# A gated cross-attention block on one core: the first chunk put in a new order, and W_proj transposed as fp32

## The chip, the cores and the metric

One core of one Trainium2 chip runs the kernel. The metric is device microseconds of one execution; the time before is the median of 3 runs, 185.71 us (185.54 to 186.31).

## The reference, cut to what matters

`x` has 2 batches of 1024 tokens of width 256, the context 64 tokens for each batch; 16 heads of depth 16; hidden width 1024; fp32 throughout.

```python
def fake_quant_weight(w, bits=8):
    qmax = 2.0 ** (bits - 1) - 1
    scale = jnp.max(jnp.abs(w)) / qmax
    wq = jnp.clip(jnp.round(w / scale), -qmax - 1, qmax) * scale
    return w + jax.lax.stop_gradient(wq - w)
def qat_lora_linear(x, W, b, A, B):
    return x @ fake_quant_weight(W).T + b + 2.0 * (x @ A.T) @ B.T
x = x + tanh(g_xattn) * attention(layernorm(x), ctx, mask)      # softmax over 64 keys, 16 heads, then Wo, bo
h = gelu(qat_lora_linear(layernorm(x), W_fc, b_fc, A_fc, B_fc))
x = x + tanh(g_ffn) * qat_lora_linear(h, W_proj, b_proj, A_proj, B_proj)
```

The scale of a weight is known only when all of it has been looked through for its largest magnitude. The rounded weights are whole numbers; the scale of W_fc goes into the GELU and that of W_proj into the last gain.

## The kernel before

The 2048 tokens are worked through in four chunks of 512 tokens (T = 4 tiles of 128). Each chunk goes through LN1, transposes, queries, scores, softmax, weighted values, the projection with Wo, LN2, the up product (8 blocks f of 128 hidden units) with GELU, and the down product. Every operand of a matmul has to have its contracted dimension on the partitions, so TensorE also transposes: the normed rows, the shifted scores (`transpose_shifted`, eight units u of a chunk, 4 transposes each), the weights. The feed-forward is exact to fp32: activations are split into a high and a low fp32r part, and the weights are used as whole numbers.

Each engine has its own program, written out by hand, and works through it in order; a semaphore between any two of them. The order of the work is the order of the calls in `attention_first` (chunk 0), `attention_body`, `attention_last` and `up` on TensorE, and in functions of the same names, or `feed_forward`, on the others. PSUM is eight banks of 128 x 512 fp32. `bank_sequence` is a table that says which result comes to which bank, and in which order; `claim(key)` makes TensorE wait until the result that last held that bank has been read, `wait_full` makes a reader wait until TensorE has filled it. So an order in which a bank goes from one result to the next is also a chain of waits. `scores(c, m)` claims banks 0 to 3 all at once. The down product of chunk c runs inside the attention of chunk c + 1; the scores of chunk c + 1 are computed within `up(c)`.

Chunk 0 has the work that occurs once:

- W_fc: VectorE takes its largest magnitude in two halves (`largest_wfc`, L682), TensorE spreads the maxima over the partitions (`spread_wmax`, L996), VectorE makes the scale (`weight_scale`, L693 to L700), GpSimd multiplies and rounds each half and clips it (`round_weights`, L335 and L337), ScalarE turns it into bf16 whole numbers (`unround_wfc`, L473; they lie in the buffer of LN2's result, `normed[:, 1]`), TensorE transposes them (`transpose_wfc`, L1006), ScalarE reads the bank (`read_wfcT`, L489).
- W_proj: the same with `largest_wproj` (L687), `unround_wproj` (L478, into the buffer `probsT[:, 1]`), `transpose_wproj` (L1027, 8 bf16 transposes to a bank, two banks), and one read of 128 x 1024 each on ScalarE (L496) and VectorE (L767).
- The rows of A_fc and A_proj (`transpose_a`, L1037), of B_fc (`transpose_bfc`, L1015), the values of the context (`values`, L983; `place_values` on ScalarE, L520), the keys (`keys_out` on VectorE, L675).

Names for the rest: `mask_scores` (VectorE, L721) reads a scores bank and adds the mask; `row_maxima` (VectorE, L727) and `shift` (GpSimd, L324) subtract the row maximum; `exponentials` (ScalarE, L439); `denominators` and `weighted_values` (TensorE, L1081, L1088); `log_denominators` and `guess_inverse` (ScalarE, L444, L448); `normalise` (VectorE, L733, L735, L739) makes `oT`; `project` (TensorE, L1098); `gated_attention` (VectorE, L747) adds to x; then LN2 (L656, L662, POOL L288 and L292, L668) and its transposes (L936); `x2T_hi` (ScalarE, L620) and `split_normed_low` (VectorE, L755); `lora1` (TensorE, L1112; ScalarE L632; VectorE `split_lora1`, L761); `up_high`, `up_low`, `up_lora` (TensorE, L1122, L1126, L1135); `gelu` and `hidden_high` (ScalarE, L527, L532); `hidden_low` (VectorE, L773); `down` (L1144).

Of the kernel before, what the change touches and what calls it, by code (L numbers as in the profile page):

```python
# [12 lines left out]
P = 128  # L13
# [15 lines left out]
def bank_sequence(chunks):  # L29
# [37 lines left out]
def flamingo_block(nc, x, ctx, mask, g_xattn, g_ffn, Wq, bq, Wk, bk, Wv, bv, Wo, bo,  # L67
# [30 lines left out]
    with ExitStack() as stack:  # L98
# [3 lines left out]
        def sem(name):  # L102
# [64 lines left out]
        wfc_int = normed[:, 1].rearrange("p t d -> p (t d)").bitcast(BF16).rearrange("p (f d) -> p f d", d=D)  # L167
        wproj_int = probsT[:, 1].rearrange("p j n -> p (j n)").bitcast(BF16)[:, 0:KD * F].rearrange("p (k f) -> p k f", f=F)
# [16 lines left out]
        x_half_loaded = [sem(f"x_half_loaded{half}") for half in range(2)]  # L185

# [9 lines left out]
        wproj_rounded, wproj_clipped, wproj_int_ready = (  # L196
            sem(f"wproj_{name}") for name in ("rounded", "clipped", "int_ready"))
# [36 lines left out]
        def _(sp):  # L234
# [21 lines left out]
            sp.wait_ge(wproj_int_ready, 2)  # L256
# [10 lines left out]
        def _(pool):  # L267
# [65 lines left out]
            def round_weights(n, half, w, rounded, clipped):  # L333
                pool.wait_ge(wscale_ready, n + 1)
# [15 lines left out]
            for u in range(UNITS):  # L350
                shift(0, u)
# [31 lines left out]
        def _(act):  # L383
# [226 lines left out]
            for c in range(CHUNKS):  # L610
# [13 lines left out]
                if c < LAST:  # L624
                    queries_out(c + 1, 1)
# [781 lines left out]
```

## Time and profile before

| | |
|---|---|
| median of 3 runs | 185.71 us (185.54 to 186.31) |
| the profiled execution | 185.64 us |
| its span on the core | 183.9 us |
| busy: TensorE, VectorE, ScalarE, GpSimd | 174.2, 132.2, 121.3, 80.9 us |
| chain of waits, by engine | TensorE 71%, VectorE 18%, DMA 4% |
| granted clock of TensorE | full in every slice |
| HBM | 44 GB/s over the span |

The span is the time between the first and the last instruction of the core; the execution's time has some 1.7 us around it. Times within the program are counted from the start of the span. The chain of waits is followed back from the last instruction, so that what stands on it set the end; busy time that is not on it had slack. A row that counts several instructions gives the start of the first and the busy time from there to the end of the last; where the next row of the engine starts before that end, instructions overlap, and the distance of the starts is what the group costs the engine.

### The profile page before, as it was taken

The numbers are of one execution on the slowest core, as the hardware profiler recorded it, in microseconds if no ns is written. First come the engines' busy times: TensorE is split into PE (matmuls) and PEld (weight loads), VectorE is DVE, ScalarE is ACT, GpSimd is POOL, SyncE is SP. The second block draws the span as 40 slices with busy tenths as digits, with TensorE's granted clock in tenths as the row PEclk, the third lists the DMA queues.
The fourth block names the chain that finished last, engine by engine and source line by source line (L and its number), as shares of the span: only waits on it lengthen the run. The fifth ranks groups of instructions, "written<-read, shape, count | busy, mean of one in ns | idle before, by whom it ended". The sixth has DMA issues, their size and how long they took to land.

```text
span 183.9 us, 3416 instructions
## 1 busy us (share of the span) xinstructions
PE 174.2 (95%) x1255; PEld 132.4 (72%) x1255; DVE 132.2 (72%) x282; ACT 121.3 (66%) x218; POOL 80.9 (44%) x110
## 2 busy tenths in 40 slices
PE   6999889899989999999999999999999999899993
PEld 5677634657759938957789659768789369678992
DVE  2869999963899937765999578649995387735514
ACT  2362679878999868253998874456998821369740
POOL 3529888479551880373353800680718003500000
PEclk9999999999999999999999999999999999999999
DMA  5899100000510000010000001010000000000003
GB/s 174 233 333 328 29 0 5 2 0 2 182 49 0 0 4 28 29 32 29 2 0 4 0 0 59 1 57 0 5 0 0 0 30 31 30 29 4 0 0 114
DMA packets 10026, 8.38 MB, mean 46 GB/s; under 512 B 3181, under 2 KB 9738, under 8 KB 10010
## 3 DMA queue, kind: packets, MB, share of 16 engines
q1 hardware_dynamic: 9554, 8.03, 13.6%
q8 instruction: 10, 0.16, 0.4%
q10 hardware_dynamic: 456, 0.14, 0.4%
q14 instruction: 6, 0.05, 0.1%
HBM read 6.07 MB, written 2.10 MB: 44 GB/s over the span
## 4 chain that ended last, share of the span: by engine, by line
PE 71%; DVE 18%; DMA 4%; issue 2%; ACT 1%; SPq 1%; POOL 1%; DVEq 0%; POOLq 0%
PE ps L1144 17%; PE ps L1122 9%; PE ps L1126 8%; PE ps L1098 6%; PE ps L1072 6%; PE ps L945 5%; DMA wfc_sb<-in_L_ffn_W_fc 4%; PE ps L1135 4%; PE ps L1061 4%; PE ps L1081 3%; DVE shifted L721 3%; DVE row_max L727 3%; PE ps L936 2%; PE ps L1088 2%; PE ps L1112 2%
## 5 line engine op out<-in xcount | busy, mean ns | idle before, releaser
L324 POOL TENSOR_TENSOR shifted<-shifted,row_max 128x512 f32<-128x512 f32 x32 | 32.8, 1043 | 31.6 <-DVE row_max L727 31.3
L1144 PE MATMUL ps<-wprojT,h_hi 128*128 128x288 f32 x120 | 34.1, 309 | 0.0
L1144 PE MATMUL ps<-wprojT,h_lo 128*128 128x288 f32 x120 | 32.5, 295 | 0.0
L527 ACT ACTIVATE ps<-ps,bias_cols,wscale 128x512 f32<-128x512 f32 x32 | 23.8, 745 | 5.2 <-PE ps L1135 5.2
L773 DVE TENSOR_TENSOR h_lo<-ps,h_hi 128x512 fp32r<-128x512 f32 x32 | 22.1, 689 | 6.5 <-ACT h_hi L532 6.4
L1144 PEld LDWEIGHTS ps<-wprojT,h_hi 128*128 128x128 f32 x120 | 22.6, 189 | 0.3
L1144 PEld LDWEIGHTS ps<-wprojT,h_lo 128*128 128x128 f32 x120 | 22.6, 188 | 0.2
L439 ACT ACTIVATE probsT<-ps 128x512 f32<-128x512 f32 x32 | 17.9, 596 | 6.9 <-PE ps L1072 6.6
L1122 PE MATMUL ps<-x2T_hi,wfcT 128*128 128x512 f32 x64 | 20.7, 413 | 0.7 <-DVE h_lo L773 0.7
L721 DVE TENSOR_TENSOR shifted<-ps,mask_neg 128x512 f32<-128x512 f32 x32 | 20.6, 682 | 0.1
L727 DVE TENSOR_REDUCE row_max<-shifted 128x8 f32<-128x512 f32 x32 | 20.4, 677 | 0.0
L532 ACT ACTIVATE h_hi<-ps 128x512 fp32r<-128x512 f32 x32 | 19.1, 598 | 1.0
L1126 PE MATMUL ps<-x2T_lo,wfcT 128*128 128x512 f32 x64 | 19.8, 400 | 0.0
L1072 PE MATMUL ps<-ident,shifted 128*128 128x128 f32 x128 | 17.7, 277 | 1.3 <-ACT probsT L439 1.0
L1072 PEld LDWEIGHTS ps<-ident,shifted 128*128 128x128 f32 x128 | 14.1, 140 | 5.4 <-issue 2.9
L288 POOL TENSOR_TENSOR var_eps<-moments,epsilon 128x2 f32<-128x2 f32 (+1 forms) x13 | 2.5, 196 | 33.2 <-DVE moments L662 33.2
L1098 PE MATMUL ps<-wo_sb,oT 128*128 128x256 f32 x64 | 15.1, 384 | 0.4 <-DVE oT L739 0.4
L452 ACT ACTIVATE t_rows<-ps,lora_gain 128x128 f32<-128x128 f32 x15 | 5.5, 369 | 14.1 <-PE ps L1144 14.1
L1122 PEld LDWEIGHTS ps<-x2T_hi,wfcT 128*128 128x128 f32 x64 | 11.3, 188 | 4.8 <-DVE h_lo L773 1.1
L945 PE MATMUL ps<-xnT,wq_sb 128*128 128x512 f32 x28 | 13.4, 599 | 0.7 <-ACT xnT L409 0.7
L1126 PEld LDWEIGHTS ps<-x2T_lo,wfcT 128*128 128x128 f32 x64 | 11.8, 188 | 2.9
L1098 PEld LDWEIGHTS ps<-wo_sb,oT 128*128 128x128 f32 x64 | 11.7, 190 | 2.7 <-DVE oT L739 1.3
(158 smaller groups left out, 329.4 us busy)
## 6 DMA issues: line engine op xcount, KB each, us to landing
wfc_sb<-in_L_ffn_W_fc SPq DMA_DIRECT2D x2, 512.0 KB, 7.6
wproj_sb<-in_L_ffn_W_proj SPq DMA_DIRECT2D x1, 1024.0 KB, 8.8
wproj_sb<-in_x SPq DMA_DIRECT2D x2, 512.0 KB, 5.2
out<-x_front SPq DMA_DIRECT2D x8, 128.0 KB, 1.7
out<-wproj_sb SPq DMA_DIRECT2D x8, 128.0 KB, 1.7
x_front<-in_x SPq DMA_DIRECT2D x2, 256.0 KB, 3.5
x_front<-in_x SPq DMA_DIRECT2D x1, 512.0 KB, 7.2
wk_sb<-in_L_xattn_Wk SPq DMA_DIRECT2D x1, 256.0 KB, 4.1
```

What stands on the lines that cost most here:

```text
L324: nc.gpsimd.tensor_tensor(scores, scores, row_max[:, u].unsqueeze(2).broadcast_to([P, HH, KC]), ALU.subtract)\
L527: nc.scalar.activation(bank(key), bank(key), ACT.Gelu, bias=bfc_cols[:, f:f + 1], scale=wscale[:, 0:1])\
L532: nc.scalar.activation(h_hi[:, f], bank(("up", c, f)), ACT.Copy).then_inc(h_hi_ready, 1)
L721: nc.vector.tensor_tensor(shifted[:, u], bank(key).rearrange("p (t j k) -> p t j k", t=T, j=2), mask_neg[:, tiles].unsqueeze(2).broadcast_ ...
L727: nc.vector.tensor_reduce(row_max[:, u], shifted[:, u].rearrange("p t j k -> p (t j) k"), AX_X, ALU.max)\
L773: nc.vector.tensor_tensor(h_lo[:, f], bank(key), h_hi[:, f].bitcast(F32), ALU.subtract)\
L945: last = nc.tensor.matmul(dst, wq_sb[:, k, m * P:(m + 1) * P], xnT[:, k], start=(k == 0), stop=(k == KD - 1))
L1072: last = nc.tensor.transpose(dst[:, t * P:(t + 1) * P], shifted[:, u, t].rearrange("p j k -> p (j k)"), ident[:])
L1098: last = nc.tensor.matmul(dst[:, t % 2 * D:(t % 2 + 1) * D], oT[:, m, t * P:(t + 1) * P], wo_sb[:, m], start=(m == 0 and t % 2 == 0), stop ...
L1122: nc.tensor.matmul(dst, wfcT[:, k, f * P:(f + 1) * P], x2T_hi[:, k], start=(k == 0), stop=False)
L1126: nc.tensor.matmul(bank(("up", c, f)), wfcT[:, k, f * P:(f + 1) * P], x2T_lo[:, k], start=False, stop=False)
L1144: last = nc.tensor.matmul(dst[:, 0:DOWN], h[:, f, t * P:(t + 1) * P], wprojT[:, f], start=(f == 0 and n == 0), stop=(f == FC - 1 and n == ...
```

## The change

The DMA queue of SyncE brings x of chunk 1 (in two halves) and Wv, bv ahead of W_fc and bo. VectorE takes the LN1 statistics of chunk 1 before the first scores, and puts `keys_out(1)` behind the first unit of scores; W_fc's maxima and scale stand between the two `normalise` calls; `low_a`, W_proj's maxima and its scale move behind LN2. ScalarE normalises chunk 1 before the first exponentials, and places the values behind the first of them. GpSimd adds bo behind the shifts, and splits B_fc ahead of rounding W_fc. TensorE transposes the shifted units 6 and 7 ahead of `weighted_values(0, 0)`, A behind the attention, and does the transposes of x of chunk 1, of B_fc and both halves of chunk 1's queries before LN2. The whole numbers of W_fc get a buffer of their own. W_proj is rounded with an added -ROUNDER in place of the lower clip, and its fp32 whole numbers are transposed directly: four banks of 4 transposes, each read once (128 x 512), with no pass on ScalarE in between.

```diff
-    order += scores(0, 0) + [(("q", 0, 1), 5), ("v", 4)] + scores(0, 1) + [("aT", 7)] + shifts(0, range(8))
-    order += [(("wmaxT", 0), 4)] + values(0, 0) + values(0, 1)
-    order += [(("wmaxT", 1), 4), (("wfcT", 0), 5), (("wfcT", 1), 6)]
+    order += scores(0, 0) + [(("q", 0, 1), 5), ("v", 4)] + scores(0, 1) + shifts(0, range(8))
+    order += [(("den", 0, 0), 0), (("o", 0, 0), 1), (("wmaxT", 0), 4), (("den", 0, 1), 2), (("o", 0, 1), 7), ("aT", 3)]
...
-                order += [(("wprojT", n), n) for n in range(2)]
+                order += [(("wprojT", n), n) for n in range(4)]
...
@@ sync: DMA queue
-            sp.dma_start(wfc_halves[0], wfc_rows[0]).then_inc(wfc_loaded[0], 16)
-            sp.dma_start(bo_gated[:], bo.partition_broadcast(P)).then_inc(bo_loaded, 16)
-            sp.dma_start(wfc_halves[1], wfc_rows[1]).then_inc(wfc_loaded[1], 16)
+            for half in range(2):
+                sp.dma_start(x_sb[1][:, 2 * half:2 * half + 2], x_chunks[1][:, 2 * half:2 * half + 2])\
+                    .then_inc(next_half_loaded[half], 16)
             sp.dma_start(wv_sb[:], Wv.rearrange("(k p) n -> p k n", p=P)).then_inc(v_loaded, 16)
             sp.dma_start(bv_row[:], bv.rearrange("(k p) -> k p", p=D)).then_inc(bv_loaded, 16)
-            sp.dma_start(x_sb[1], x_chunks[1]).then_inc(x_loaded[1], 16)
+            for half in range(2):
+                sp.dma_start(wfc_halves[half], wfc_rows[half]).then_inc(wfc_loaded[half], 16)
+            sp.dma_start(bo_gated[:], bo.partition_broadcast(P)).then_inc(bo_loaded, 16)
...
-            sp.wait_ge(wproj_int_ready, 2)
+            for n in range(4):
+                wait_full(sp, ("wprojT", n))
             for c in range(2, CHUNKS):
                 sp.dma_start(x_sb[c], x_chunks[c]).then_inc(x_loaded[c], 16)
@@ gpsimd
+            def round_wproj(half):
+                w = wproj_halves[half]
+                pool.wait_ge(wscale_ready, 2)
+                nc.gpsimd.tensor_scalar(w, w, wscale_inv[:, 1:2], ROUNDER, ALU.mult, ALU.add).then_inc(wproj_rounded, 1)
+                pool.wait_ge(wproj_rounded, half + 1)
+                nc.gpsimd.tensor_scalar(w, w, ROUNDER + QMAX, -ROUNDER, ALU.min, ALU.add).then_inc(wproj_int_ready, 1)
...
+            inverse_deviation(0, slice(0, T), 3)
+            mean_offsets(1)
+            for u in range(UNITS):
+                shift(0, u)
             pool.wait_ge(rows_gated, 1)
             pool.wait_ge(normed_ready[0], T)
             add_rows(0, bo_gated, x_bo_ready)
-            for u in range(UNITS):
-                shift(0, u)
-            for half in range(2):
-                round_weights(0, half, wfc_halves[half], wfc_rounded, wfc_clipped)
-            inverse_deviation(0, slice(0, T), 3)
-            mean_offsets(1)
             bfc_split()
+            round_wfc(0)
+            round_wfc(1)
@@ scalar, attention_first
-            gate_row(bo_gated, 0)
             queries_out(0, 1)
+            normalise_input(1, range(T))
...
                 exponentials(0, 0)
+                place_values()
                 exponentials(0, 1)
-                place_values()
...
+                gate_row(bo_gated, 0)
                 log_denominators(0, 0)
...
+                spread_a()
+                normed_transposed(1)
+                read_bfcT(0)
+                read_bfcT(1)
+                unround_wfc(0)
+                gate_row(bproj_gated, 1)
                 unround_wfc(1)
+                queries_out(1, 0)
                 read_wfcT(0)
...
+                queries_out(1, 1)
@@ vector, feed_forward
                 if c == 0:
-                    nc.vector.tensor_scalar(ffn_gain[:], wscale[:, 1:2], gates_tanh[:, 1:2], None, ALU.mult)
+                    low_a()
+                    largest_wproj(0)
...
                 split_normed_low(c)
+                if c == 0:
+                    largest_wproj(1)
...
                 split_lora1(c)
+                if c == 0:
+                    weight_scale(1)
+                    nc.vector.tensor_scalar(ffn_gain[:], wscale[:, 1:2], gates_tanh[:, 1:2], None, ALU.mult)
...
-                    if c == 0 and f == 0:
-                        read_second_wprojT()
+                    if c == 0 and f in (2, 3):
+                        read_wprojT(2 * (f - 2) + 1)
@@ tensor, transpose_wproj and up
-                dst = claim(key).bitcast(BF16)
-                for c in range(FC // 2):
-                    f = n * FC // 2 + c
+                dst = claim(key)
+                for c in range(2):
                     for k in range(KD):
                         last = nc.tensor.transpose(dst[:, c * D + k * P:c * D + (k + 1) * P],
-                                                   wproj_int[:, k, f * P:(f + 1) * P], ident_bf[:])
+                                                   wproj_sb[:, k, (2 * n + c) * P:(2 * n + c + 1) * P], ident[:])
...
+                if c == 0:
+                    spread_wmax(1)
                 for f in range(EARLY):
                     up_low(c, f)
...
-                    if c == 0 and f == 3:
-                        transpose_wproj(1)
-                    if c < LAST and f == (4 if c else 5):
+                    if c == 0 and f in (3, 4):
+                        transpose_wproj(2 * (f - 3))
+                        transpose_wproj(2 * (f - 3) + 1)
+                    if c < LAST and f == (4 if c else 6):
                         scores(c + 1, 1)
```

How the instructions stand, in three places. VectorE from the keys to the first two calls of `normalise` (`shifted` are the masked scores, `row_max` their maxima, `wmax` the maxima of a weight); before:

```order
L675 SCALAR_TENSOR_TENSOR k_blocks<-ps,bias_cols,pair_rows 128x128 x2
L682 TENSOR_REDUCE wmax<-wfc_sb 128x1
L675 SCALAR_TENSOR_TENSOR k_blocks<-ps,bias_cols,pair_rows 128x128 x2
L721 TENSOR_TENSOR shifted<-ps,mask_neg 128x512 x4
L727 TENSOR_REDUCE row_max<-shifted 128x8 x4
L721 TENSOR_TENSOR shifted<-ps,mask_neg 128x512 x4
L727 TENSOR_REDUCE row_max<-shifted 128x8 x4
L682 TENSOR_REDUCE wmax<-wfc_sb 128x1
L687 TENSOR_REDUCE wmax<-wproj_sb 128x1
```

and of the change:

```order
L679 SCALAR_TENSOR_TENSOR k_blocks<-ps,bias_cols,pair_rows 128x128 x2
L660 BN_STATS stats<-x_front 128x6 x4
L666 BN_AGGR moments<-stats 128x2 x4
L725 TENSOR_TENSOR shifted<-ps,mask_neg 128x512
L731 TENSOR_REDUCE row_max<-shifted 128x8
L679 SCALAR_TENSOR_TENSOR k_blocks<-ps,bias_cols,pair_rows 128x128 x2
L725 TENSOR_TENSOR shifted<-ps,mask_neg 128x512 x3
L731 TENSOR_REDUCE row_max<-shifted 128x8 x3
L725 TENSOR_TENSOR shifted<-ps,mask_neg 128x512
L731 TENSOR_REDUCE row_max<-shifted 128x8
```

The wait for W_fc ahead of the second keys has gone, the statistics of chunk 1 stand there, and units 4 to 7 now come mask, maximum, mask, maximum.

TensorE around LN2's transposes of chunk 0 (`ps<-ident,normed`), before:

```order
L936 MATMUL ps<-ident,normed 128x128 x8
L1015 MATMUL ps<-ident,bfc_parts 128x128 x8
L945 MATMUL ps<-xnT,wq_sb 128x512 x2
L1122 MATMUL ps<-x2T_hi,wfcT 128x512 x4
L1112 MATMUL ps<-x2T_hi,afcT 128x512 x2
L1112 MATMUL ps<-x2T_lo,afcT 128x512 x2
```

and of the change:

```order
L1024 MATMUL ps<-ident,bfc_parts 128x128 x8
L1106 MATMUL ps<-wo_sb,oT 128x256 x4
L954 MATMUL ps<-xnT,wq_sb 128x512 x2
L1015 MATMUL ps<-ident_bf,wfc_int 128x128 x8
L954 MATMUL ps<-xnT,wq_sb 128x512 x2
L1015 MATMUL ps<-ident_bf,wfc_int 128x128 x8
L945 MATMUL ps<-ident,normed 128x128 x8
L1130 MATMUL ps<-x2T_hi,wfcT 128x512 x4
```

B_fc's transposes and the second half of chunk 1's queries stood between LN2's transposes and the first up product, and now stand ahead of them: nothing is left between.

VectorE behind the low parts of LN2's result in chunk 0 (`t` is the low-rank product, `h_lo` the low part of the hidden values), of the change:

```order
L691 TENSOR_REDUCE wmax<-wproj_sb 128x1
L765 SCALAR_TENSOR_TENSOR t<-ps,lora_gain,t 64x512
L697 TENSOR_REDUCE wmax_all<-ps 128x1
L699 TENSOR_SCALAR wscale<-wmax_all 128x1
L702 RECIPROCAL wscale_inv<-wscale 128x1
L704 TENSOR_SCALAR lora_gain<-wscale_inv 128x1
L895 TENSOR_SCALAR ffn_gain<-wscale,gates_tanh 128x1
L725 TENSOR_TENSOR shifted<-ps,mask_neg 128x512 x4
L777 TENSOR_TENSOR h_lo<-ps,h_hi 128x512
```

Before, the masking of chunk 1's scores followed the row of `t` directly; W_proj's second maximum and its scale now stand around that row.

## Rows read from the trace of the kernel before

**Rows 1.** The page: busy us and share of the span of each engine

```profile
PE 174.2 (95%) x1255; PEld 132.4 (72%) x1255; DVE 132.2 (72%) x282; ACT 121.3 (66%) x218; POOL 80.9 (44%) x110
```

**Rows 2.** The chain of waits, in order: start us, us, what

```profile
3.34 7.43 DMA wfc_sb<-in_L_ffn_W_fc
...
39.33 0.87 PE ps L1015 x8
40.20 1.72 PE ps L945 x4
...
43.77 1.10 PE ps L1061 x32
44.87 1.13 PE ps L1126 x4
...
46.46 0.46 PE ps L1027 x8
...
56.73 2.13 PE ps L1144 x16
...
70.64 3.45 PE ps L1098 x16
...
95.76 2.13 PE ps L1144 x16
```

**Rows 3.** Timeline of VectorE: start us, us, line, shapes, count, idle before

```profile
12.45 2.47 DVE L721 TENSOR_TENSOR shifted<-ps,mask_neg 128x512 f32<-128x512 f32 x4
14.84 2.46 DVE L727 TENSOR_REDUCE row_max<-shifted 128x8 f32<-128x512 f32 x4
...
33.59 0.75 DVE L747 SCALAR_TENSOR_TENSOR x_front<-ps,gates_tanh,x_front 128x512 f32<-128x512 f32 x1
...
38.10 0.74 DVE L668 TENSOR_SCALAR normed<-x_front,moments,rstd 128x256 f32<-128x256 f32 x2 [0.26 <-POOL rstd L292]
...
45.31 2.48 DVE L721 TENSOR_TENSOR shifted<-ps,mask_neg 128x512 f32<-128x512 f32 x4
...
49.80 1.23 DVE L767 CAST wprojT<-ps 128x1024 fp32r<-128x1024 bf16 x1 [0.35 <-PE ps L1027]
```

**Rows 4.** Timeline of ScalarE in chunk 0

```profile
19.47 0.60 ACT L439 ACTIVATE probsT<-ps 128x512 f32<-128x512 f32 x1 [1.48 <-PE ps L1072]
19.96 1.15 ACT L520 ACTIVATE v_blocks<-ps 64x128 f32<-64x128 f32 x4
...
25.36 0.63 ACT L448 ACTIVATE den_guess<-den_ln 128x512 f32<-128x512 f32 x1
26.15 1.09 ACT L439 ACTIVATE probsT<-ps 128x512 f32<-128x512 f32 x2 [0.16 <-PE ps L1072]
```

**Rows 5.** Timeline of GpSimd: rounding half of W_fc

```profile
25.14 1.13 POOL L335 TENSOR_SCALAR wfc_sb<-wfc_sb,wscale_inv 128x1024 f32<-128x1024 f32 x1 [0.73 <-DVE wscale_inv L698]
26.35 1.04 POOL L337 TENSOR_SCALAR wfc_sb<-wfc_sb 128x1024 f32<-128x1024 f32 x1
```

**Rows 6.** Timeline of TensorE in chunk 0

```profile
11.10 1.17 PE L1061 MATMUL ps<-k_blocks,qT 32*128 32x128 f32 x32
...
19.51 0.64 PE L1037 MATMUL ps<-ident,aproj_sb 16*128 16x16 f32 x8
...
27.29 1.06 PE L1081 MATMUL ps<-probsT,pair_ones 128*32 128x512 f32 x8 [0.74 <-ACT probsT L439]
28.29 0.43 PE L996 MATMUL ps<-ident,wmax 128*128 128x128 f32 x2
28.65 1.06 PE L1088 MATMUL ps<-probsT,v_blocks 128*32 128x512 f32 x8
...
51.68 0.74 PE L1122 MATMUL ps<-x2T_hi,wfcT 128*128 128x512 f32 x2 [0.70 <-DVE h_lo L773]
...
56.57 0.29 PE L1144 MATMUL ps<-wprojT,h_hi 128*128 128x288 f32 x1
```

**Rows 7.** Windows: us, busy of PE, PEld, DVE, ACT, POOL, PEclk, DMA, GB/s

```profile
21.00:24.00 3.00, 2.08 (x16) 1.18 (x18) 3.00 (x4) 2.31 (x5) 3.00 (x4) 1.00 0.00 0
```

More of the change, by code:

```diff
@@ L48, in bank_sequence @@
             order += [(("down", c - 1, t), DOWN_BANKS[t]) for t in range(4)]
-        order += [(("proj", c, pair), pair) for pair in range(2)]
-        if c + 1 < chunks:
+            order += [(("proj", c, pair), pair) for pair in range(2)]
+        if 0 < c < chunks - 1:
             order += [(("xT", c + 1, k), INPUT_BANKS[k]) for k in range(2)] + [(("q", c + 1, m), 2 + m) for m in range(2)]
-        if c == 0:
-            order += [(("bfcT", 0), 5), (("bfcT", 1), 6)]
         up_banks = UP_BANKS if c + 1 < chunks else LAST_UP_BANKS
-        order += [(("x2T", c, k), k) for k in range(2)] + [(("up", c, f), up_banks[f]) for f in range(2)]
+        order += [(("x2T", c, k), k) for k in range(2)]
+        order += [(("up", c, f), up_banks[f]) for f in range(2)]
         order += [(("lora1", c), 5 if c + 1 < chunks else 2)] + [(("up", c, f), up_banks[f]) for f in range(2, 8)]
@@ L185, in flamingo_block @@
         x_half_loaded = [sem(f"x_half_loaded{half}") for half in range(2)]
+        next_half_loaded = [sem(f"next_half_loaded{half}") for half in range(2)]
         idents_zeroed, consts_ready, pair_ones_ready = sem("idents_zeroed"), sem("consts_ready"), sem("pair_ones_ready")
@@ L367, in _ @@
                 if c == 0:
-                    pool.wait_ge(normed_ready[1], T)
-                    for half in range(2):
-                        round_weights(1, half, wproj_halves[half], wproj_rounded, wproj_clipped)
+                    round_wproj(0)
+                    round_wproj(1)
                     bproj_split()
@@ L812, in _ @@
             keys_out(0)
-            largest_wfc(0)
-            keys_out(1)
+            for half in range(2):
+                dve.wait_ge(next_half_loaded[half], 16)
+                layernorm_stats(0, 1, (2 * half, 2 * half + 1))
+            layernorm_moments(0, range(T), 4)
             dve.wait_ge(mask_ready, 1)
             def attention_first():
-                for m in range(KD):
-                    for u in range(m * PAIRS, (m + 1) * PAIRS):
-                        mask_scores(0, u)
-                    for u in range(m * PAIRS, (m + 1) * PAIRS):
-                        row_maxima(0, u)
+                mask_scores(0, 0)
+                row_maxima(0, 0)
+                keys_out(1)
+                for u in range(1, PAIRS):
+                    mask_scores(0, u)
+                for u in range(1, PAIRS):
+                    row_maxima(0, u)
+                for u in range(PAIRS, UNITS):
+                    mask_scores(0, u)
+                    row_maxima(0, u)
+                largest_wfc(0)
                 largest_wfc(1)
-                largest_wproj(0)
+                normalise(0, 0)
                 weight_scale(0)
-                largest_wproj(1)
-                normalise(0, 0)
-                dve.wait_ge(x_loaded[1], 16)
-                layernorm_stats(0, 1, range(T))
-                layernorm_moments(0, range(T), 3)
                 normalise(0, 1)
-                low_a()
-                weight_scale(1)
             def attention_start(c):
@@ L844, in attention_body @@
                 layernorm_stats(0, c + 1, range(T))
-                layernorm_moments(0, range(T), c + 3)
+                layernorm_moments(0, range(T), c + 4)
                 t2_low(c - 1, 0)
```

92 lines of the change are left out of this document (38 added, 54 removed).

## The prediction

> **What bounds the kernel now.** I read the page first, then the chain of waits, then each engine's timeline up to 60 us. On the page TensorE is busy for 95% of the span [rows 1]. The chain says where it is not the bound: up to LN2's transposes, near 38.5 us, it lies almost wholly on VectorE, and begins with a DMA of W_fc that ends at 10.77, for which VectorE waits and behind which the second keys stand [rows 2]. From there on it is almost all TensorE. The down product of chunk 0 starts at 56.73, that of chunk 1 at 95.76 [rows 2]: 39.03 us a chunk. Nothing in that period is touched, so the question is how much earlier than at 56.57 [rows 6] TensorE can begin `down(0, 0, 0)`. What is won there stays won, if nobody else becomes late.
>
> **The head, on VectorE.** The wait for W_fc and its maximum go from in front of the masks [rows 2]. In their place stand four statistics of x and their moments, 1.7 us together. x's two halves take the place of W_fc's first half in the queue and are together as large, so I let them land by 10.8; two statistics are done by then, and VectorE is free at 12.0. But the scores are full only at 12.27 [rows 6], so the first mask begins at 12.33, where it began at 12.45 [rows 3]: 7.43 us of DMA on the chain turn out to be worth 0.12. Now the losses. `keys_out(1)`, about 0.5, stands behind unit 0. Four masks in a row start 0.60 apart (12.45 to 14.84), and the last ends 0.68 after its start (2.47 less three times 0.60) [rows 3]; a maximum right behind its own mask has to wait for that end, so 5 units lose 0.11 each, 0.55. The second half of the scores needs all four banks read, so it starts at 16.1, a microsecond later. The eighth maximum ends at 23.1 where it was 22.06.
>
> **The attention, on ScalarE and TensorE.** ScalarE normalises chunk 1 in time that was idle. TensorE ends the values at 19.4 (16.1, 1.17 of scores, 0.5 of transposes, 1.6 of values), the four placings cost 1.15 and some 0.1 more [rows 4], so exponential 1 starts at 20.7 where it started at 19.47 [rows 4]. From there banks 5 and 6 are handed to and fro: transposes to exponential 0.69, exponential 0.60, hand-over 0.05 to 0.15. That gives exponentials 3 and 5 at 22.1 and 23.5; then `gate_row`, 0.5, the logarithm at 24.5 and its inverse, 0.63 each [rows 4], up to 25.8, and exponentials 6 and 7 at 25.7 and 26.2, the last done at 26.8. Before it was done at 27.24 (26.15 + 1.09) [rows 4] and released the denominators at 27.29 [rows 6]. Now these start at 26.85, no `spread_wmax(1)` (28.29 to 28.65) stands behind them, and TensorE is through with `weighted_values(0, 1)` at 28.65. Before, they began only then and took 1.0 more [rows 6]: 1.0 us won.
>
> **TensorE to the end of LN2's transposes.** From 28.65 I find it always supplied: A's ten small transposes 0.72 (eight are 0.64 [rows 6]), x 0.87 as B_fc, the first half of project 1.72 (half of 3.45), B_fc 0.87, the second half 1.72, queries twice 1.72 [rows 2] with W_fc's transposes twice 0.46 (as eight bf16 ones of W_proj [rows 2]), LN2's transposes 0.87: 11.1, so 39.8. The others keep up, just. GpSimd, with bo and B_fc first, clips W_fc's second half by 33.6 (four passes of 1.13 and 1.04 with their gaps, 4.6 [rows 5], from 29.0); TensorE wants it at 38.4. VectorE has `oT` at 31.4 but must wait for the second half of project, which stands behind B_fc: `gated_attention` starts at 33.9 (before, 33.59), and the normed rows end 5.25 later, as from 33.59 to 38.84 [rows 3], at 39.15. So LN2 as such comes 0.3 **later**.
>
> **From LN2 to the scores of chunk 1.** Before, 0.87 and 1.72 us lay between those transposes and the up product [rows 2], and covered the copies of the high part. They are done earlier now, but the cover is gone: TensorE waits 0.7 for ScalarE's first copy (one of 128 x 512 is 0.60 [rows 4], and two hand-overs) and 0.27 for its second. VectorE has `low_a` and one maximum of W_proj (together 1.8) in front of the low parts, which end at 42.2; the last of `lora1` wait 0.2 for them. Scores start at 42.65, before 43.77 [rows 2]: **1.1 us won**, the most at any place.
>
> **The rest of the up product, where it is given back.** TensorE: scores 1.10, `spread_wmax` 0.36, low parts and lora 1.59 (44.87 to 46.46) [rows 2], the blocks f at 1.15 to 1.23. W_proj's transposes are 16 in fp32 and not 16 in bf16: eight in fp32 took 0.87, eight in bf16 0.46 [rows 2], so 0.82 more, all on the path. Up to `scores(1, 1)`, now behind f = 6, that is 10.7, so 53.3. VectorE: `split_lora1` lets the next in at 44.25, then the scale 0.91 and gain 0.17, four masks 2.40, three pairs of low part and maximum 3.58, a read of 128 x 512 (half of 1.23 [rows 3], 0.62), a pair 1.19, and the read that frees bank 3, 0.68 to its end: 53.8. `scores(1, 1)` needs that bank. So TensorE waits 0.5, scores and f = 7 follow (2.3), and `down` starts at 56.2. Against 56.57 [rows 6] **0.37 us are won**. VectorE's masks start at 45.33, as they did (45.31 [rows 3]): the scale took what `lora1` gave. The wait of 0.70 before f = 5 [rows 6] goes, and one of 0.5 before the scores comes. The two passes taken from ScalarE are worth nothing: TensorE doesn't wait for it there. GpSimd's four passes for W_proj (4.6 again [rows 5]) end at 49.75, 0.2 before TensorE wants the second half. x of chunks 2 and 3 is loaded from 50.9 on, 4 us later than before, and wanted near 60: hidden.
>
> **The sum.** The profiled execution took 185.64 and would take 185.27; the median of the runs lies 0.07 higher, so **185.3**. A measurement of this kernel can tell about 0.5% (0.93 us) from no change, and this is less.
>
> **Bounds.** Nothing in the trace shows banks 5 and 6 changing hands right behind the values. If the exponentials run at their own 0.55 (1.09 for two [rows 4]), TensorE is through 0.8 earlier: 184.5. If every one of three pairs waits for a transposing of its own, 0.69 each, it is 2.1 later: 187.3. I take the middle, as two in a row are what the rows show for the last pair.
>
> **Rivals.**
> 1. *The supply is better than I work out* (0.27). The 0.8 of the bounds, and 0.4 of the wait for bank 3: 184.1. For it: VectorE sheds 2.24 us of maxima, `low_a` and a scale before LN2, and it was the bound there. Against it: TensorE is full from 28.65 in my sum, and VectorE's shed work comes back behind LN2.
> 2. *Slower: ScalarE's queue in the first attention* (0.12). Place: `place_values` ahead of exponential 1, behind values that come late since the second scores wait for four masks. Price: if two of the three pairs lose a transposing, `weighted_values(0, 1)` ends 1.4 later, and as TensorE has no gap behind it, all of it passes through: 186.7. From 0.37 us on it turns the change into a loss.
> 3. *TensorE's clock* (0.04). The granted clock was full even where TensorE was busy for only 2.08 of 3 us [rows 7], and the new order has such stretches, transposes mainly, from 18 to 27 us. At the lower level the 3.45 us of project [rows 2] that follow would take 6.9: 188.7. The Trainium skill (TensorE: Matmul & The Clock Gate, Part 4: PE-mode transpose) says that transposing doesn't count as activity for the clock the way a matmul does; by that rule a run of transposes speaks against this change, and the clock would fall to 1.2 GHz. The trace gives it little support: 21 to 24 us holds mainly transposes, at 1.00 [rows 7].
> 4. That the change doesn't do what it says has no chance of its own: the order shows every piece moved.
>
> **How the numbers follow.** My own case has 0.57, and from 184.5 to 186.1. The range takes in rival 1 by 184.0 and reaches 186.5; outside are the clock, most of rival 2, and a gain larger than I can see, 0.2 together. Faster by over 0.5%: rival 1 and a little of my case, 0.29. Slower by over 0.5%: half of rival 2, the clock, a tail of mine, 0.12. Within: 0.59.
>
> **What would show it.** Right: first mask near 12.3, eighth maximum ending near 23.1, last exponential of chunk 0 ending at 26.8; TensorE without a gap from 28.6 to 39.8; scores of chunk 1 at 42.65; TensorE waiting for VectorE's read of W_proj before `scores(1, 1)`; `down` at 56.2, and 39.0 from there to the next chunk's. Wrong: denominators waiting for an exponential beyond 27.5, a clock below 1.00, x's halves landing beyond 11.3, or `down` starting outside 55.7 to 56.9.

## The result, and the profile after

| | before | after |
|---|---|---|
| median, same chip | 185.62 us (4 runs) | 191.82 us (4 runs, 190.38 to 192.01) |
| ratio, 95% interval | | 1.0299 [1.0261, 1.0338] |
| profiled execution, its span | 185.64, 183.9 us | 191.85, 190.1 us |
| `down(0, 0, 0)` starts | 56.57 [rows 6] | 62.62 |

The change makes the kernel 3.0% slower. I had forecast 185.3 us and no change that can be told; the measured time lies 5.3 us beyond the end of my range. Of the four executions of the change, one took 190.38 us, with a mean granted clock of 1.000; the other three took 191.79 to 192.01, at 0.982 to 0.991. The page after, with the granted clock's slices and the chain by engine; [rows 1] is the row of before that answers to the first:

```profile
PE 175.9 (93%) x1255; PEld 134.1 (71%) x1255; DVE 133.0 (70%) x283; ACT 120.0 (63%) x217; POOL 86.0 (45%) x110
...
PEclk9999999999997999999999999999999999999999
...
PE 77%; DVE 9%; POOL 7%; ACT 2%; DMA 2%; issue 1%; DVEq 0%
```

GpSimd, which hardly stood on the chain before, has 7% of it, and one slice in forty has a lower clock. In the chain of waits (start us, us, what) the two passes that matter (L349) stand with nothing between them but the other half's multiply pass (L347):

```profile
46.84 3.64 POOL wproj_sb L349
50.49 1.12 POOL wproj_sb L347
51.68 3.64 POOL wproj_sb L349
...
62.79 2.12 PE ps L1152 x16
...
101.89 2.12 PE ps L1152 x16
```

From one down product to the next it is 39.10 us, where it was 39.03 [rows 2]: nearly all of the loss is there before 62.8 us. GpSimd's timeline (start us, us, line, shapes, idle before) shows the clip of one half of W_fc and then both halves of W_proj:

```profile
30.38 1.04 POOL L341 TENSOR_SCALAR wfc_sb<-wfc_sb 128x1024 f32<-128x1024 f32 x1
...
45.63 1.14 POOL L347 TENSOR_SCALAR wproj_sb<-wproj_sb,wscale_inv 128x1024 f32<-128x1024 f32 x1 [7.00 <-DVE wscale_inv L702]
46.84 3.64 POOL L349 TENSOR_SCALAR wproj_sb<-wproj_sb 128x1024 f32<-128x1024 f32 x1
...
51.68 3.63 POOL L349 TENSOR_SCALAR wproj_sb<-wproj_sb 128x1024 f32<-128x1024 f32 x1
```

L341 and L349 have the same shapes, types and engine. L341 clips (min, max) in 1.04 us; L349 clips and takes the rounder away (min, add) in 3.64. TensorE's timeline shows what that does:

```profile
26.96 1.06 PE L1089 MATMUL ps<-probsT,pair_ones 128*32 128x512 f32 x8
...
28.81 0.29 PE L1045 MATMUL ps<-ident,afc_sb 16*128 16x16 f32 x2
...
40.89 1.36 PE L1130 MATMUL ps<-x2T_hi,wfcT 128*128 128x512 f32 x4 [0.67 <-ACT x2T_hi L628]
...
43.09 1.17 PE L1069 MATMUL ps<-k_blocks,qT 32*128 32x128 f32 x32
...
47.95 0.39 PE L1143 MATMUL ps<-t,bfcT 128*128 128x512 f32 x1
50.54 1.09 PE L1035 MATMUL ps<-ident,wproj_sb 128*128 128x128 f32 x8 [2.20 <-POOL wproj_sb L349]
...
52.41 0.40 PE L1143 MATMUL ps<-t,bfcT 128*128 128x512 f32 x1
55.36 1.15 PE L1035 MATMUL ps<-ident,wproj_sb 128*128 128x128 f32 x8 [2.55 <-POOL wproj_sb L349]
56.21 1.16 PE L1130 MATMUL ps<-x2T_hi,wfcT 128*128 128x512 f32 x2
57.16 1.06 PE L1134 MATMUL ps<-x2T_lo,wfcT 128*128 128x512 f32 x2
...
62.62 0.29 PE L1152 MATMUL ps<-wprojT,h_hi 128*128 128x288 f32 x1
```

There are two waits for GpSimd. Behind the second, two products of 128 x 512 take 1.16 us, where two of the same kind take 0.74 in [rows 6], and the next two take 1.06. The windows (us; busy of PE, PEld, DVE, ACT, POOL; PEclk; DMA share; GB/s) say why:

```profile
21.00:24.00 3.00, 2.14 (x18) 1.41 (x20) 2.93 (x5) 2.36 (x5) 2.64 (x3) 1.00 0.00 0
...
48.00:51.00 3.00, 0.80 (x6) 0.46 (x5) 3.00 (x6) 2.94 (x5) 3.00 (x2) 1.00 0.00 0
51.00:54.00 3.00, 1.81 (x11) 1.23 (x9) 2.58 (x5) 1.75 (x4) 2.92 (x2) 1.00 0.00 0
54.00:57.00 3.00, 1.64 (x10) 1.55 (x11) 0.45 (x1) 0.82 (x2) 2.92 (x6) 0.88 0.00 0
57.00:60.00 3.00, 3.00 (x9) 2.27 (x8) 0.83 (x2) 1.28 (x2) 3.00 (x4) 0.55 0.73 243
```

TensorE was busy for 4.25 of the 9 us from 48 to 57, and then ran at nearly the lower of its two levels (1.2 GHz) from 57 to 60, at 0.55 of the higher one. From 60 us on the clock is 1.00 again. VectorE's timeline, last, for the steps of the prediction:

```profile
12.40 0.69 DVE L725 TENSOR_TENSOR shifted<-ps,mask_neg 128x512 f32<-128x512 f32 x1 [0.37 <-PE ps L1069]
...
22.48 0.69 DVE L731 TENSOR_REDUCE row_max<-shifted 128x8 f32<-128x512 f32 x1
...
34.21 0.75 DVE L751 SCALAR_TENSOR_TENSOR x_front<-ps,gates_tanh,x_front 128x512 f32<-128x512 f32 x1 [2.75 <-PE ps L1106]
...
45.74 2.47 DVE L725 TENSOR_TENSOR shifted<-ps,mask_neg 128x512 f32<-128x512 f32 x4
```

**The account.** The times are starts of TensorE's rows. My forecast had `down` at 56.2. Up to the scores of chunk 1 the real schedule is 0.44 later than mine (43.09 for 42.65). TensorE stands still from 48.18 (47.95 and the 0.23 that one `up_lora` costs) to 50.54, 2.36 us, and from 52.64 (52.41 and 0.23) to 55.36, 2.72 us. The forecast wait of 0.5 before `scores(1, 1)` isn't there. And the low clock costs 1.52, which the third experiment measures. 56.2 + 0.44 + 5.08 - 0.5 + 1.52 = 62.74, measured 62.62.

### The profile page after: what moved, and what is told of

It reads as the page before. It is cut to its first block, busy times and chain, and to the rows that moved or that the text cites. A ratio compares the mean times of both kernels' runs of the same rounds, so it can differ in the third digit from the quotient of the medians.

```text
span 190.1 us, 3419 instructions
## 1 busy us (share of the span) xinstructions
PE 175.9 (93%) x1255; PEld 134.1 (71%) x1255; DVE 133.0 (70%) x283; ACT 120.0 (63%) x217; POOL 86.0 (45%) x110
## 4 chain that ended last, share of the span: by engine, by line
PE 77%; DVE 9%; POOL 7%; ACT 2%; DMA 2%; issue 1%; DVEq 0%
PE ps L1152 16%; PE ps L1130 8%; PE ps L1106 7%; PE ps L1134 7%; PE ps L1080 6%; PE ps L954 5%; POOL wproj_sb L349 4%; PE ps L1089 4%; PE ps L1069 3%; PE ps L1143 3%; PE ps L1096 3%; PE ps L945 3%; DVE row_max L731 2%; DVE shifted L725 2%; PE ps L1120 2%; DMA x_front<-in_x 2%
## 5 line engine op out<-in xcount | busy, mean ns | idle before, releaser
L1130 PE MATMUL ps<-x2T_hi,wfcT 128*128 128x512 f32 x64 | 21.3, 423 | 0.7 <-ACT x2T_hi L628 0.7
L1134 PE MATMUL ps<-x2T_lo,wfcT 128*128 128x512 f32 x64 | 20.4, 410 | 0.0
L1130 PEld LDWEIGHTS ps<-x2T_hi,wfcT 128*128 128x128 f32 x64 | 11.8, 196 | 4.4 <-issue 1.5
L1134 PEld LDWEIGHTS ps<-x2T_lo,wfcT 128*128 128x128 f32 x64 | 12.4, 197 | 3.0
```

Source lines behind the costliest of these rows:

```text
L1130: nc.tensor.matmul(dst, wfcT[:, k, f * P:(f + 1) * P], x2T_hi[:, k], start=(k == 0), stop=False)
L1134: nc.tensor.matmul(bank(("up", c, f)), wfcT[:, k, f * P:(f + 1) * P], x2T_lo[:, k], start=False, stop=False)
```

## Experiments

Three explanations of the 3.64 us were open. **Theory A**: it belongs to the pair of operations, min and then add. **Theory B**: it belongs to the size of the constants (ROUNDER is near 12.6 million), which a pass over numbers near them might work through slowly. **Theory C**: it belongs to the place, beside VectorE's masks, which might hold GpSimd up. Beside these stood the question how much of the loss is the wait and how much TensorE's clock.

**add_min.** The change, with the two operations of the second pass exchanged.

```diff
-nc.gpsimd.tensor_scalar(w, w, ROUNDER + QMAX, -ROUNDER, ALU.min, ALU.add)
+nc.gpsimd.tensor_scalar(w, w, -ROUNDER, QMAX, ALU.add, ALU.min)
```

> The changed kernel with one edit: GpSimd's second pass over W_proj is written as (add -ROUNDER, min QMAX) and no longer (min ROUNDER + QMAX, add -ROUNDER); the numbers are the same. Theory A (the pass is slow because of its pair of operations, min followed by add; 3.64 us where the clip of W_fc takes 1.04): the pass takes 1.0 to 1.2 us, TensorE does not wait for it, the clock stays full, down starts at 56.2 to 56.9, and the time is 185.3 to 186.0, a ratio of 0.998 to 1.002 to the kernel before. Theory B (it is slow because of the large constant or because a rounder of 1.26e7 is subtracted): 3.6 us again and 191.8. Theory C (GpSimd is held up by VectorE and ScalarE, which are busy in that stretch): 3.6 us again.

190.85 us, ratio 1.028 [1.0231, 1.0328]. The pass is as slow as before, so A in its narrow form, that only this order is slow, falls; `down` starts at 63.24 in this profiled execution.

```profile
47.35 3.65 POOL L349 TENSOR_SCALAR wproj_sb<-wproj_sb 128x1024 f32<-128x1024 f32 x1
```

**old_order_min_add.** The order, the bf16 path and all else of the kernel before; only W_proj's second pass is (min, add), and ScalarE's pass copies without its bias.

```diff
+if n:
+    nc.gpsimd.tensor_scalar(w, w, ROUNDER + QMAX, -ROUNDER, ALU.min, ALU.add).then_inc(clipped, 1)
+    return
...
-nc.scalar.activation(wproj_int[...], wproj_halves[n], ACT.Copy, bias=-ROUNDER)
+nc.scalar.activation(wproj_int[...], wproj_halves[n], ACT.Copy)
```

> The kernel before, with its order and its bf16 transposes, in which only GpSimd's clip of W_proj is the changed kernel's (min, add), and ScalarE's pass a plain copy. Theory A: each of the two passes takes 3.6 us where it took 1.04, so the second half is whole numbers 5.2 us later, at 48.8 and not at 43.6; TensorE waits for the first half at 46.3 for about 1 us and for the second at 49.2 for about 2; 187.5 to 190. Theories B and C: B as A; C about 1.04 to 2 us a pass, since VectorE is mostly idle from 40 to 44.5, and a time within 0.5% of the kernel before.

189.13 us, ratio 1.0176 [1.013, 1.0222]: this one instruction form costs the old kernel 1.8%, with nothing moved. I had expected TensorE to wait ahead of W_proj's transposes. It doesn't: ScalarE, whose pass comes in between, waits 1.18 and 1.88 us for the two halves, and its later work reaches the others late; TensorE waits 1.23 and 0.87 us behind the second transposes. GpSimd and VectorE beside it:

```profile
40.97 3.64 POOL L338 TENSOR_SCALAR wproj_sb<-wproj_sb 128x1024 f32<-128x1024 f32 x1
...
45.80 3.63 POOL L338 TENSOR_SCALAR wproj_sb<-wproj_sb 128x1024 f32<-128x1024 f32 x1
```

```profile
40.70 1.29 DVE L758 TENSOR_TENSOR x2T_lo<-ps,x2T_hi 128x512 fp32r<-128x512 f32 x2 [0.93 <-ACT x2T_hi L623]
46.31 0.76 DVE L764 SCALAR_TENSOR_TENSOR t<-ps,lora_gain,t 64x512 fp32r<-64x512 f32 x1 [4.32 <-ACT t L635]
```

VectorE is idle from 41.99 to 46.31, while the first pass runs from 40.97 to 44.61. It takes 3.64, as long as the second (3.63), which runs beside the masks (47.10 to 49.58): theory C falls. The Trainium skill (SBUF — State Buffer, Who interferes with whom) says that VectorE and GpSimd get in each other's way only over a shared pair of ports, when VectorE reads two operands from SBUF or runs in a two-port mode; the masks read PSUM and one operand of SBUF, and by that they should not disturb GpSimd: the runs agree.

**idle_fill.** The change, with the slow pass kept, and 36 and 42 idle products of 128 x 128 bf16 on TensorE in the two places where it waits. Nobody reads them.

```diff
-pe.wait_ge(wproj_int_ready, n // 2 + 1)
 key = ("wprojT", n)
 dst = claim(key)
+if n % 2 == 0:
+    for _ in range(36 if n == 0 else 42):
+        nc.tensor.matmul(dst[:, 0:P], ident_bf[:], ident_bf[:], start=True, stop=True)
+pe.wait_ge(wproj_int_ready, n // 2 + 1)
```

> The changed kernel with its slow passes kept, in which TensorE, while it waits for the halves of W_proj, computes 36 and 42 bf16 products of 128 columns that nobody reads, in the bank that the transposes then fill. If the clock's fall to 0.88 and 0.55 between 54 and 60 us costs something of its own: the clock stays at 1.00 there, and the time is 1 to 2 us below the changed kernel's 191.8, at 190 to 191. If the fall is only a symptom: 191.8 again.

190.43 us, ratio 1.0244 [1.0208, 1.028]; span 188.6 against the change's 190.1. Windows, and TensorE's timeline:

```profile
54.00:57.00 3.00, 2.82 (x34) 2.51 (x30) 0.51 (x1) 0.83 (x2) 2.92 (x6) 1.00 0.00 0
57.00:60.00 3.00, 3.00 (x41) 2.28 (x40) 0.87 (x3) 2.27 (x4) 3.00 (x4) 1.00 0.76 247
```

```profile
55.36 1.09 PE L1038 MATMUL ps<-ident,wproj_sb 128*128 128x128 f32 x8 [0.18 <-POOL wproj_sb L349]
...
61.10 0.30 PE L1155 MATMUL ps<-wprojT,h_hi 128*128 128x288 f32 x1
```

Both kernels begin the second group of transposes at 55.36; `down` follows 5.74 us later here and 7.26 in the change. So the clock is 1.52 us of the loss between these two traces, and it fell because TensorE stood still. Over whole executions the size is less sure. The intervals of this kernel and of the change, 1.0299 [1.0261, 1.0338], overlap, and four of the six executions of add_min, on the same chip as this run, took 190.31 to 191.24 with granted clocks of 0.987 and 0.988, beside 190.39 to 191.23 here. The Trainium skill (TensorE: Matmul & The Clock Gate, HAM oscillation — how this bites in real kernels) tells of a kernel whose TensorE waits for data between bursts and begins each burst at the lower level. The two traces agree with it for the second wait, 0.55 behind it when it is empty and 1.00 when it is filled, but not for the first: behind 2.36 empty us the change has 1.00 from 51 to 54.

**pairs** and **pairs_short.** A series of passes over the dead buffer of W_fc at the end of GpSimd's program, one after another, each with another pair of operations (p, q below, with the constants a and b): 128 x 1024 fp32 behind the program of add_min, and 128 x 512 behind that of mult_add (below). They are extra work, so their own times say nothing.

```diff
+pool.wait_ge(pair_timed, i)
+nc.gpsimd.tensor_scalar(w, w, a, b, ALU.p, ALU.q).then_inc(pair_timed, 1)
```

> As add_min, and behind GpSimd's last work, where it is idle, eleven passes over half of W_fc (128 x 1024 fp32, dead by then), each with another pair of operations or constants; they add nothing to the output. Theory A: (mult, add), (min, max) 1.0 to 1.15 us, (min, add) 3.6 us with either size of constant. Theory B: every pass with ROUNDER is slow or none, and (min 2.0, add 1.0) is fast. The pairs (add, min), (max, add), (min, mult), (add, add), (min, min) show whether it is the second operation, the first, or the pair.

> As mult_add, and behind GpSimd's last work ten passes over a quarter of W_fc (128 x 512 fp32), each with another pair of operations. From the eleven passes of pairs only (mult, add) and (min, max) were fast. If just these two pairs are: (mult, add) 0.62 us, all others 1.8 to 1.9. If a multiplication first is what counts: (mult, mult), (mult, subtract), (mult, max), (mult, min) are fast too. If a pair is symmetric: (max, min) is fast.

Four rows of the first and three of the second, in the order of the program; L394 is (mult 1, add ROUNDER), L396 (min, max), L404 (mult 1, add -1), L406 (min 2, add 1); L395 (mult, add), L397 (max, min), L399 (mult, mult):

```profile
164.77 1.06 POOL L394 TENSOR_SCALAR wfc_sb<-wfc_sb 128x1024 f32<-128x1024 f32 x1
165.91 1.04 POOL L396 TENSOR_SCALAR wfc_sb<-wfc_sb 128x1024 f32<-128x1024 f32 x1
...
178.20 1.05 POOL L404 TENSOR_SCALAR wfc_sb<-wfc_sb 128x1024 f32<-128x1024 f32 x1
179.33 3.64 POOL L406 TENSOR_SCALAR wfc_sb<-wfc_sb 128x1024 f32<-128x1024 f32 x1
```

```profile
160.46 0.63 POOL L395 TENSOR_SCALAR wfc_sb<-wfc_sb 128x512 f32<-128x512 f32 x1
161.17 1.94 POOL L397 TENSOR_SCALAR wfc_sb<-wfc_sb 128x512 f32<-128x512 f32 x1
163.19 0.62 POOL L399 TENSOR_SCALAR wfc_sb<-wfc_sb 128x512 f32<-128x512 f32 x1
```

| pair | 128 x 1024 | 128 x 512 |
|---|---|---|
| (mult, add) | 1.05 to 1.06 | 0.63 |
| (min, max) | 1.04 | |
| (mult, mult), (add, mult) | | 0.62 |
| (min, add), (add, min), (max, add), (min, mult), (add, add), (min, min) | 3.63 to 3.64 | |
| (max, min), (mult, subtract), (subtract, mult), (mult, max), (mult, min), (max, max), (subtract, add) | | 1.92 to 1.94 |

(min 2, add 1) is as slow as (min, add) with ROUNDER, and (mult 1, add ROUNDER) as fast as (mult 1, add -1): theory B falls. What is left is A in a wide form: of 17 pairs, four are fast and all others are slow, and the order within a pair matters: (min, max) is fast and (max, min) slow. From the two sizes a fast pass takes (1.05 - 0.63) / 512 = 0.8 ns for each element of a row, and a slow one (3.64 - 1.94) / 512 = 3.3 ns, if the slow pairs of both sizes are one group; no slow pair was timed at both. Why just these four, no run shows. The Trainium skill (GPSIMD Engine Reference, 4.1 Engine selection) compares GpSimd with VectorE and calls its operations of one input roughly line-rate; the fast pairs agree (1.05 us for 1024 elements, where VectorE's 128 x 512 rows start 0.60 apart), the slow ones take 3.5 times that, and there the measurement decides.

**mult_add.** The change with its second pass in a fast pair. It leaves out the upper clip at 127, besides the lower one, which the change leaves out already.

```diff
-nc.gpsimd.tensor_scalar(w, w, ROUNDER + QMAX, -ROUNDER, ALU.min, ALU.add)
+nc.gpsimd.tensor_scalar(w, w, 1.0, -ROUNDER, ALU.mult, ALU.add)
```

> The changed kernel with GpSimd's second pass over W_proj as (mult 1.0, add -ROUNDER); it leaves out the clip at 127, which cannot bind since the scale is the largest magnitude over 127. Theory A (the pair of operations is the whole cause of the loss, the order of the first chunk is not): the pass takes 1.05 us, the wait of TensorE for GpSimd goes, the clock stays at 1.00, VectorE's read of the fourth bank ends at 54.2, down starts at 56.4 to 56.8, and the time is 185.3 to 186.0, a ratio of 0.998 to 1.002. Theory D (the new order itself costs something beside the pass): above 186.5.

185.97 us, ratio 0.9997 [0.997, 1.0025]. Its profiled execution took 187.01 us and is already 1.2 late at the scores of chunk 1, so distances in it count and not positions. GpSimd, then TensorE, and last, from the trace of before, the scores of chunk 1:

```profile
48.04 1.06 POOL L349 TENSOR_SCALAR wproj_sb<-wproj_sb 128x1024 f32<-128x1024 f32 x1
```

```profile
44.29 1.17 PE L1069 MATMUL ps<-k_blocks,qT 32*128 32x128 f32 x32
...
55.52 1.17 PE L1069 MATMUL ps<-k_blocks,qT 32*128 32x128 f32 x32 [0.69 <-DVE wprojT L771]
...
57.89 0.29 PE L1152 MATMUL ps<-wprojT,h_hi 128*128 128x288 f32 x1
```

```profile
43.70 1.17 PE L1061 MATMUL ps<-k_blocks,qT 32*128 32x128 f32 x32
```

No wait for GpSimd is left, the 3% are gone, and the wait forecast before `scores(1, 1)` is there: 0.69, forecast 0.5. So the slow pair is the whole loss that can be told. What the rest of the change wins by the scores of chunk 1 is 0.61 us (43.70 before, 43.09 in the change), where I had forecast 1.1. It is given back before `down`: from the scores to `down` it is 13.60 us here and was 12.87 before.

**old_order_fp32.** What the fp32 transposes cost alone: the order of before, W_proj through four banks in fp32, without ScalarE's pass, with (mult, add) and so without the clip at 127.

```diff
-dst = claim(key).bitcast(BF16)
+dst = claim(key)
...
-                               wproj_int[:, k, f * P:(f + 1) * P], ident_bf[:])
+                               wproj_sb[:, k, (2 * n + c) * P:(2 * n + c + 1) * P], ident[:])
...
 if c == 0 and f == 3:
-    transpose_wproj(1)
+    transpose_wproj(2)
+    transpose_wproj(3)
```

> The kernel before, in its order, with W_proj transposed as fp32 whole numbers through four banks and no pass on ScalarE (GpSimd's second pass as mult_add). TensorE's transposes take 1.74 us and no longer 0.93, all on its path: if nothing else moves, 0.8 us longer, 186.2 to 186.7. If ScalarE's two passes (1.05 each) were what TensorE waited for before f = 5: no change, 185.4 to 186.0.

187.51 us, ratio 1.0065 [1.0036, 1.0094]. By the ratio it is 1.2 us longer than before, where I had expected 0.8:

```profile
54.28 1.17 PE L1061 MATMUL ps<-k_blocks,qT 32*128 32x128 f32 x32 [1.52 <-DVE wprojT L768]
...
57.82 0.29 PE L1144 MATMUL ps<-wprojT,h_hi 128*128 128x288 f32 x1
```

`down` starts at 57.82, 1.25 later than in [rows 6]. Two groups of eight transposes take 0.83 and 0.79, 0.7 more than twice the 0.46 of the bf16 ones [rows 2]. The wait of 0.70 before f = 5 [rows 6] is gone, and the second scores wait 1.52 for VectorE's second read of W_proj. Against this kernel mult_add, which has the same second pass, is 0.7% faster (0.9997 to 1.0065), some 1.3 us. Not all of that need be the order of the first chunk: the change also puts the second scores behind f = 6, and not f = 5, and reads W_proj at other places, and that wait depends on both. The new order with the bf16 path, and the old order with these places, weren't tried.

**early_scale.** mult_add, with W_proj's maxima in VectorE's wait for `project` (2.75 us in the rows above), its spread ahead of the queries of chunk 1, and its scale ahead of the low parts. The masks of chunk 1 no longer stand behind them. The table of banks changes with it.

```diff
 normalise(0, 1)
+largest_wproj(0)
+largest_wproj(1)
...
-largest_wproj(0)
+weight_scale(1)
...
-    largest_wproj(1)
...
-    weight_scale(1)
...
+spread_wmax(1)
 queries(1, 0)
```

> As mult_add, but VectorE takes both maxima of W_proj behind the second normalise, where it waited 2.75 us for the projection, TensorE spreads them ahead of chunk 1's queries, and the scale is made before the low parts. If VectorE's queue behind LN2 is what gives back the gain (my step on the rest of the up product): masks of chunk 1 start at 44.7 and not at 45.7, TensorE waits no more for the fourth bank before scores(1, 1), down starts at 55.5 to 55.8, and the time is 184.5 to 184.9. If TensorE is the bound there anyway: within 0.3 us of mult_add.

185.30 us, ratio 0.9959 [0.9934, 0.9985]; I had expected 184.5 to 184.9. The scores of chunk 1 start at 43.41 in its trace, `scores(1, 1)` at 53.84 and `down` at 56.21, which I had expected at 55.5 to 55.8. From the scores to `down` it is 12.80 us, 0.8 less than in mult_add. VectorE can't begin the masks before `t` is done, for which it waits 1.87 us, so of the microsecond taken from in front of them 0.8 comes through.

**early_scale_cover.** Besides, the transposes of W_fc's second half go behind LN2's, to cover ScalarE's first copy.

```diff
-    transpose_wfc(1)
...
 transpose_normed("x2T", 1, c, range(2, T))
+if c == 0:
+    transpose_wfc(1)
```

> As early_scale, with the transposes of W_fc's second half moved behind those of LN2's result, into TensorE's wait of 0.67 us for the first high copy. If that wait is real idle time on the path: 0.3 to 0.5 us below early_scale, 184.1 to 184.5. If the copies of the wfcT bank then come too late for f = 4: no gain.

184.94 us, ratio 0.9929 [0.9903, 0.9955]; I had expected 184.1 to 184.5. The interval overlaps that of early_scale, so the times alone don't show that the cover gains anything. The wait that the change opened by leaving nothing between LN2's transposes and the up product is 0.22 where it was 0.67:

```profile
41.54 1.36 PE L1129 MATMUL ps<-x2T_hi,wfcT 128*128 128x512 f32 x4 [0.22 <-ACT x2T_hi L628]
```

The last two runs put a clip at 127 back into this kernel. **early_cover_min_add** has the change's own slow pass (the diff of mult_add, undone):

> The kernel of early_scale_cover with the change's own second pass (min, add) put back, so that nothing of the computation is left out. If only the pass's own 3.64 us counts, and only where TensorE waits for it: from the multiply pass at 41.8 (early_scale_cover) the first half is ready at 46.7, wanted at 48.7, no wait; the second is ready at 51.5, wanted at 50.7, a wait of 0.8, which takes in the 0.2 that TensorE waits for VectorE before scores(1,1). Down 0.6 to 0.8 later than with the short pass, clock 1.00 throughout, 185.5 to 185.8. The rival, that a long pass on GpSimd disturbs the others (or delays x and the shifts behind it, which now end near 57), gives waits for shifted beyond 58.7 and 186.5 or more.

185.64 us, ratio 0.9968 [0.9951, 0.9985]. GpSimd, then TensorE:

```profile
42.26 3.64 POOL L349 TENSOR_SCALAR wproj_sb<-wproj_sb 128x1024 f32<-128x1024 f32 x1
```

```profile
50.77 1.09 PE L1034 MATMUL ps<-ident,wproj_sb 128*128 128x128 f32 x8 [0.65 <-POOL wproj_sb L349]
```

The same two slow passes that cost 3.0% where the scale came at 45.5 cost 0.3% where it comes 4.6 us earlier (0.9968 beside the 0.9941 of the next run, the two intervals just overlapping). In this trace TensorE doesn't wait for the first half at all and waits 0.65 for the second, and its granted clock is 1.00 in every window around them. **early_cover_three** does the second pass in two, both of a fast pair, and has both clips, the lower one too:

```diff
-pool.wait_ge(wproj_rounded, half + 1)
+pool.wait_ge(wproj_rounded, 2 * half + 1)
+nc.gpsimd.tensor_scalar(w, w, ROUNDER + QMAX, ROUNDER - QMAX - 1, ALU.min, ALU.max).then_inc(wproj_rounded, 1)
+pool.wait_ge(wproj_rounded, 2 * half + 2)
 nc.gpsimd.tensor_scalar(w, w, 1.0, -ROUNDER, ALU.mult, ALU.add).then_inc(wproj_int_ready, 1)
```

> The kernel of early_scale_cover with three passes over each half of W_proj: multiply and round, both clips (min, max), and the rounder taken away as (mult 1.0, add), so that the whole computation is there. Each pass is of a pair that was short (1.12, 1.04, 1.05): 3.4 us a half with gaps; halves ready at 45.2 and 48.6, wanted at 48.7 and 50.7. No wait on TensorE, same as early_scale_cover: 184.8 to 185.2, ratio 0.992 to 0.996. If three passes cost more than their rows say, the second half is late and the ratio is above 0.998.

184.92 us, ratio 0.9941 [0.9922, 0.9961]:

```profile
42.07 1.04 POOL L349 TENSOR_SCALAR wproj_sb<-wproj_sb 128x1024 f32<-128x1024 f32 x1
43.19 1.05 POOL L351 TENSOR_SCALAR wproj_sb<-wproj_sb 128x1024 f32<-128x1024 f32 x1
```

Two fast passes, 2.2 us with their gap, do more than the slow one does in 3.64, and TensorE waits for neither half. This version is 0.6% below the kernel before, measured on the same chip, and leaves nothing out. The gain is small, but the interval lies below 1. The change was not measured beside it; at 1.0299 of the kernel before it is far above both.

## Why the prediction was wrong

**The step that failed** stands in the part on the rest of the up product: GpSimd's four passes for W_proj were "4.6 again [rows 5]" and so ready 0.2 before TensorE wants the second half. [Rows 5] hold a (mult, add) and a (min, max). The change's second pass is a (min, add), which the trace of before doesn't contain, and I priced it by a row of the same engine, shape and number of operations. I should have treated it as not shown and bounded it from both sides. The slack at hand was 0.3 us for the first half and 0.2 for the second: with 1.04 in place of 3.64, 46.84 + 1.04 = 47.88 is ahead of 48.18, and the second would be 5.2 us earlier than its 55.31, at 50.1, ahead of about 50.3 (52.64 less the first wait). A term with so little slack, and with an operation that no row shows, needed a bound of its own. Even at twice the 1.04 us TensorE would have waited for both halves. A second term was too large as well, though it alone would have left me in the range: the 1.1 us won by the scores of chunk 1 are 0.61. Of the missing 0.5, 0.44 is the lateness listed below, and the rest comes from taking the start of before (43.77) from the chain of waits, where the timeline has 43.70.

**The clock** was my rival 3, but for another reason and at another place: I looked for it at the transposes from 18 to 27 us. There it stayed at 1.00 in all three windows of the change (21 to 24 us is shown above). From 19.45 to 23.53 us TensorE does nothing but transposes, 20 of them with waits between, so what the prediction cites of the Trainium skill (TensorE: Matmul & The Clock Gate, Part 4: PE-mode transpose) isn't borne out by this trace. The clock fell at 54 to 60 us, behind idle time that I didn't foresee, and cost 1.5 us, not 3.4. It is a consequence of the failed step and no cause of its own.

**The steps that held.** First mask 12.40 (12.33), the eighth maximum ends at 23.17 (23.1), denominators at 26.96 (26.85), `weighted_values(0, 1)` done at 28.81 (28.65), `gated_attention` at 34.21 (33.9), LN2's transposes done near 40.1 (39.8), ScalarE's copy waited for 0.67 (0.7), the scores of chunk 1 at 43.09 (42.65), masks at 45.74 (45.33). Each is 0.1 to 0.4 later than worked out, and together this is 0.4 at the scores, the lateness of the masks being the same one and not a second. From the scores to `down` it is 13.60 in mult_add (13.55), and the gap before the second scores is 0.69 (0.5). Without the slow pair the kernel is at 0.9997 [0.997, 1.0025] of before; my 185.3 was 0.998, within it, but the gain of 0.37 us that it stood for isn't shown. **Rival 2**, the queue of ScalarE, didn't come: the exponentials end at 26.9. **Rival 1**, better supply, didn't either.

**What the change's order is worth.** With the reads and the second scores where the change has them, about 1.3 us against the same fp32 path in the old order, which costs about as much. A gain that can be measured comes only with an earlier scale of W_proj (early_scale); that the cover adds to it is likely from the shorter wait in the trace, but not shown by the times.

## What to carry to other kernels

Price an elementwise pass by a row with the same pair of operations, not only with the same engine and shape; where no row has it, time the pair by itself at the end of a program before building an order on it. Look up the slack of every producer that is moved closer to its reader: the two slow passes cost 3.0% with 0.3 us of slack and 0.3% with 4 us more of it. And a wait on TensorE can cost more than its length, as the work behind it may run at the lower clock (here 1.52 us on top of 5.08).

## What the runs showed of the hardware that was not expected

GpSimd's two-operation pass over fp32 has two speeds: 0.8 ns for each element of a row with (mult, add), (min, max), (mult, mult) and (add, mult), and 3.3 ns with the thirteen other pairs tried; neither the constants nor VectorE's work beside it changes that. TensorE's granted clock fell to 0.55 in 57 to 60 us, when TensorE was busy again, behind 9 us in which it had been busy for 4.25; in old_order_min_add, with single waits of 1.23 and 0.87 us, it stayed at 1.00 there.
